# Text preparation and layer 0's patch work in another order, a bank of its own for the last feed-forward product, and another order at the end of the second scan

**Trace summary.** The page is one execution under the profiler, slowest core; times in us unless marked ns, Lnnn a source line. Parts: engine busy times, 40 slices in busy tenths (PEclk is TensorE's granted clock), DMA queues, the critical chain, the costliest instruction groups (busy, mean ns, idle before and its releaser), DMA issues. The chain is left out here.

```text
span 435.3 us, 10538 instructions; the slowest of 8 cores (426.2 to 435.3 us)
## 1 busy us (share of the span) xinstructions
PE 355.8 (82%) x4047; PEld 256.8 (59%) x4047; DVE 325.0 (75%) x757; ACT 225.5 (52%) x485; POOL 177.7 (41%) x198
## 2 busy tenths in 40 slices
PE   0077968988888989889989885998989976969896
PEld 0064746976667977678867674464655543545353
DVE  2584777788788987888858788888999887793222
ACT  1322895676776958877568653266633313230230
POOL 5115352215561233632154521653778754561100
PEclk9997995899998999999989999898999996898976
DMA  6779905434357096350710210000000000000001
GB/s 146 200 199 248 217 4 147 116 98 108 145 148 201 8 137 211 94 146 2 139 15 2 64 33 10 2 1 0 2 0 3 2 0 0 2 0 2 0 0 46
DMA packets 18707, 31.53 MB, mean 72 GB/s; under 512 B 3274, under 2 KB 12209, under 8 KB 18402
## 3 DMA queue, kind: packets, MB, share of 16 engines
q1 hardware_dynamic: 18078, 29.24, 27.2%
q10 hardware_dynamic: 388, 1.24, 1.2%
q0 software_dynamic: 192, 0.39, 0.3%
HBM read 30.25 MB, written 0.50 MB: 71 GB/s over the span
## 5 line engine op out<-in xcount | busy, mean ns | idle before, releaser
L1256 POOL TENSOR_TENSOR shift<-key_bias,neg_max 128x384 bf16<-128x384 bf16 x64 | 53.0, 858 | 66.2 <-DVE neg_max L1056 66.2
L2078 POOL TENSOR_TENSOR y<-y,products 128x328 f32<-128x328 f32 x48 | 60.3, 1257 | 45.4 <-DVE products L1999 41.4
L1798 ACT ACTIVATE decay<-dt,a_neg 128x326 f32<-128x326 f32 x48 | 27.0, 565 | 48.5 <-DVE factors L2016 47.9
L1550 PE MATMUL quad<-u,wC 128*128 128x328 f16 (+1 forms) x240 | 45.2, 323 | 8.2 <-DVE products L1999 8.2
L1550 PE MATMUL quad<-u,wB 128*128 128x328 f16 (+1 forms) x240 | 43.7, 315 | 2.1 <-DVE products L1982 2.1
L1999 DVE TENSOR_TENSOR products<-quad,factors 128x656 f32<-128x656 f32 x45 | 36.8, 817 | 8.6 <-PE quad L1550 8.5
L2016 DVE TENSOR_TENSOR_SCAN factors<-decay,products 128x328 f32<-128x328 f32 x48 | 39.9, 831 | 0.1
L1550 PEld LDWEIGHTS quad<-u,wC 128*128 128x128 f16 (+1 forms) x240 | 22.3, 102 | 25.0 <-DVE products L1999 13.9
L1056 DVE TENSOR_REDUCE neg_max<-txt_scores 128x6 f32<-128x768 f32 x32 | 29.1, 950 | 9.0 <-PE txt_scores L651 9.0
L881 ACT ACTIVATE probsT<-txt_scores 128x768 f32<-128x768 f32 x32 | 25.9, 809 | 17.7 <-PE txt_scores L668 16.8
L1550 PEld LDWEIGHTS quad<-u,wB 128*128 128x128 f16 (+1 forms) x240 | 24.3, 101 | 14.5 <-DVE products L1982 2.4
(11 more groups left out here) (317 smaller groups left out, 890.7 us busy)
## 6 DMA issues: line engine op xcount, KB each, us to landing
w_raw<-in_w SPq DMA_DIRECT2D x12, 192.0 KB
w_raw<-in_w SPq DMA_DIRECT2D x4, 576.0 KB
stage<-in_wB SPq DMA_DIRECT2D x12, 192.0 KB
tok_w<-in_tok_w SPq DMA_DIRECT2D x2, 1152.0 KB, 11.9
stage<-in_wC SPq DMA_DIRECT2D x12, 192.0 KB
w_qkv_raw<-in_wqkv SPq DMA_DIRECT2D x9, 240.0 KB
tok_xT<-in_tok_xT SPq DMA_DIRECT2D x2, 912.0 KB, 15.0
w_raw<-in_w SPq DMA_DIRECT2D x4, 384.0 KB
```

What stands on the lines that cost most here:

```text
L1256: nc.gpsimd.tensor_tensor(shift[:, r], key_bias[:, g % B:g % B + 1, :].to_broadcast([P, 3, S]), neg_max[:, r].unsqueeze(2).to_broadcast([P ...
L1550: last = nc.tensor.matmul(bank[:, 0:W2T], w[0:r, piece, a, at], u16[0:r, j, b, :], start=(k == 0), stop=(k == len(PASSES) - 1))
L1798: nc.scalar.activation(decay[:, n % 2, :, 1:], dt[:, j, segment(n)].rearrange("p (s t) -> p s t", s=2)[:, :, 1:], ACT.Exp, scale=a_neg[:, ...
L2078: nc.gpsimd.tensor_tensor(total, total, cstate_of(m), ALU.add).then_inc(s_acc, 1)
```

**Starting point.**

| what | before |
|---|---|
| median of 3 executions | 436.5 us (436.14 to 438.46) |
| profiled execution, its own time | 437.07 us |
| its span, slowest core (core 4) | 435.3 us |
| spans of the 8 cores | 426.2 to 435.3 us |
| granted clock of core 4, mean | 0.932 |
| PE, DVE, ACT, POOL busy | 355.8, 325.0, 225.5, 177.7 us |
| 0 to 33.8 us: PE, DVE, ACT busy | 8.97, 18.46, 8.70 us; DMA share 0.73 |
| 33.8 to 71 us: PE, DVE, ACT busy | 29.11, 25.40, 24.19 us; clock 0.83, DMA share 0.65 |

**Computes.**

```python
def tok(x, gamma, beta, W, b):                 # 36 patch rows of 3840
    tokens = patchify(shifted_concat(x), 16)
    return layernorm(tokens, gamma, beta) @ W + b

def txt(ids, mask, ...):
    h = layer_norm(emb_word[ids] + emb_pos, emb_ln_s, emb_ln_b)
    for l in range(4):
        q, k, v = (heads(h @ W[l] + b[l]) for W, b in ...)
        a = band_attention(q, k, v, mask)      # 12 heads of 16, window +-64
        h = layer_norm(h + a @ Wo[l] + bo[l], ln1_s[l], ln1_b[l])
        f = gelu(h @ W1[l] + b1[l])
        h = layer_norm(h + f @ W2[l] + b2[l], ln2_s[l], ln2_b[l])
    return h

def ssm(x, ...):                               # causal convolution, then a scan, state of 16
    u, v = split(x @ Wi + bi); u = conv4(u)
    dt = softplus(u @ Wdt + bdt); Bt = u @ WB + bB; Ct = u @ WC + bC
    s = s * exp(dt * A) + dt * Bt * u;  y = sum(Ct * s) + D * u
    return (y * sigmoid(v)) @ Wo + bo

h = concat([tok(x, ...), txt(x_txt, mask, ...)], axis=1)
h = h + ssm(layernorm(h), ...)
return h + slot_experts(layernorm(h), ...)     # two softmaxes over 32 slots, 8 experts with gelu
```

**Patch.**

- SyncE: the rows that the first layer and the patch work need are no longer issued behind the embedding's loads at once: the queue first waits until the four gathers of text rows have landed, and the patch rows' load comes behind layer 0's feed-forward weights.
- DVE, start: the statistics and norms of the four embeddings are spread between the steps of the first sample; the last one's norm comes after the first scores have been reduced.
- ACT and DVE, layer 0: the high halves of the feed-forward weights come before the sample loop, the low halves one step earlier than before, the patch rows' means before the loop and squares and variances spread over it, the high half of the first scan weights one step earlier. The product of the variance is written over the squares and no longer over the rows.
- DVE, all layers: `image.add` comes ahead of `make_low(…, 1)` and `x_low`.
- PE: the last feed-forward product of the program goes to bank 4 and doesn't wait for bank 6.
- PE, second scan: `back_T3` comes a unit later, and the last unit's product and the six `keep_busy` products come ahead of `back_x`.

```diff
 
+    def wait_gathered(self, engine):
+        for u in range(B):
+            engine.wait_ge(self.gathered[u], 16)
+
     def wait_mask(self, engine):
...
         self.acc, self.sums = sb("tok_acc", [P, 2, D]), sb("tok_sums", [P, IMG_EXTRA + 2])
+        self.mult = sb("tok_mult", [P, WF], F16)
         self.b_row, self.ones = sb("tok_b", [1, D]), sb("tok_ones", [1, P])
...
 
-    def row_buffers(self, sb):
-        self.rows, self.mult = sb("tok_x", [P, 2, WF]), sb("tok_mult", [P, WF], F16)
+    def row_buffer(self, sb):
+        self.rows = sb("tok_x", [P, 2, WF])
 
...
 
-    def variance(self, dve):
-        vector = self.nc.vector
-        for k in range(2):
-            r = self.part(k)
-            dve.wait_ge(self.squared, k + 1)
-            vector.tensor_tensor_reduce(self.rows[0:r, k], self.sq[0:r, k], self.mult[0:r], 1.0 / PD, 0.0,
-                                        ALU.mult, ALU.add, self.var[0:r, k:k + 1]).then_inc(self.var_steps, 1)
-        dve.wait_ge(self.var_steps, 2)
-        vector.tensor_scalar(self.var_eps[:], self.var[:], EPS, None, ALU.add).then_inc(self.var_ready, 1)
+    def variance(self, dve, k):
+        vector, r = self.nc.vector, self.part(k)
+        dve.wait_ge(self.squared, k + 1)
+        vector.tensor_tensor_reduce(self.sq[0:r, k], self.sq[0:r, k], self.mult[0:r], 1.0 / PD, 0.0,
+                                    ALU.mult, ALU.add, self.var[0:r, k:k + 1]).then_inc(self.var_steps, 1)
+        if k == 1:
+            dve.wait_ge(self.var_steps, 2)
+            vector.tensor_scalar(self.var_eps[:], self.var[:], EPS, None, ALU.add).then_inc(self.var_ready, 1)
 
     def wait_rows_read(self, engine):
-        engine.wait_ge(self.var_steps, 2)
+        engine.wait_ge(self.squared, 2)
 
...
         with ExitStack() as before_gelu:
-            image.row_buffers(lambda name, shape, dt=F32: before_gelu.enter_context(nc.sbuf_tensor(name, shape, dt)))
+            image.row_buffer(lambda name, shape, dt=F32: before_gelu.enter_context(nc.sbuf_tensor(name, shape, dt)))
         fT, fT16 = sb("fT", [P, 2, NF * S]), sb("fT16", [P, 2, 2, NF * S], F16)
...
         def ffn2_out(w):
+            if w == L * B - 1:
+                return bank[4][:, 0:D]
             return bank[0 if w % B == 1 else 6][:, 0:D]
...
                 embed.load(sp, consts, s_id, q_scale)
-                image.load_rows(sp)
+                embed.wait_gathered(sp)
                 weights.load_attn_rows(sp, 0)
...
                 weights.load_ffn(sp, 0)
+                image.load_rows(sp)
                 weights.load_ffn_rows(sp, 0)
...
                         pe.wait_ge(f_g, 2 * w)
-                    else:
+                    elif w < L * B - 1:
                         pe.wait_ge(f_c, w - (u == 2))
...
                         act.wait_ge(f_2, B * l)
-                        weights.ffn_high(act, l, 1)
+                    else:
+                        weights.ffn_high(act, 0, 0)
+                    weights.ffn_high(act, l, 1)
                     if l == 1:
...
                             high_qv(g + u + 2)
-                        if l == 0 and u == 0:
-                            weights.ffn_high(act, 0, 0)
-                        if l == 0 and u == 1:
-                            image.squares(act)
-                        if l == 0 and u == 2:
-                            ssm_weights.make_high(act, 0)
                         if u == 2 and l < image.N_BATCHES:
...
                         if l == 0 and u == 0:
-                            weights.ffn_high(act, 0, 1)
+                            image.squares(act)
                         if u == (0 if l else 1) and l + 1 < L:
...
                             ssm_weights.make_high(act, 2 * l - 1)
-                        if l and u == 1:
+                        if u == 1:
                             ssm_weights.make_high(act, 2 * l)
...
                 embed.statistics(dve, H, 0)
-                embed.statistics(dve, H, 1)
+                weights.first_attn_low(dve, 0)
                 embed.normalised(dve, H, 0, f_h)
-                embed.normalised(dve, H, 1, f_h)
-                weights.first_attn_low(dve, 0)
                 weights.first_attn_low(dve, 1)
                 x_low(0)
-                embed.statistics(dve, H, 2)
-                embed.statistics(dve, H, 3)
+                embed.statistics(dve, H, 1)
                 dve.wait_ge(s_nkp, 1)
...
                 nc.vector.tensor_scalar(pad_row[:], no_keys[0:1], float(N_PAD), None, ALU.mult).then_inc(s_valid, 1)
+                embed.normalised(dve, H, 1, f_h)
                 low_k(0)
+                halves_q(0)
+                embed.statistics(dve, H, 2)
+                x_low(1)
                 embed.normalised(dve, H, 2, f_h)
-                halves_q(0)
-                x_low(1)
-                embed.normalised(dve, H, 3, f_h)
-                low_k(1)
                 negative_max(0, 0)
                 negative_max(0, 2)
+                low_k(1)
+                embed.statistics(dve, H, LAST)
                 for l in range(L):
...
                         ffn_norm(g - 1)
+                    if l == 0:
+                        image.mean(dve, 0)
+                        image.mean(dve, 1)
+                        embed.normalised(dve, H, LAST, f_h)
                     if l == 1:
...
                         negative_max(g + u + 1, 2)
+                        if l == 0 and u:
+                            image.variance(dve, u - 1)
                         if u:
...
                             attention_norm(g + u - 1)
-                        if l == 0 and u == 0:
-                            image.mean(dve, 0)
-                        if u == (0 if l else 1):
+                        if u == 0:
                             weights.ffn_low(dve, l, 0)
-                        if u == (1 if l else 2):
+                        if u == 1:
                             weights.ffn_low(dve, l, 2)
...
                             halves_q(g + u + 2)
-                        if l == 0 and u == 0:
-                            image.mean(dve, 1)
-                        if u == (0 if l else 1):
+                        if u == 0:
                             weights.ffn_low(dve, l, 1)
-                        if l == 0 and u == 2:
-                            image.variance(dve)
                         if u == 1 and l:
...
                     ffn_norm(g + 1)
-                    if l + 1 == L:
+                    if l < image.N_BATCHES:
+                        image.add(dve, bank[5], l)
+                    else:
                         image.finish(dve, bank[5], bank[7])
...
                         gelu_low(g + 3)
-                    if l < image.N_BATCHES:
-                        image.add(dve, bank[5], l)
                     ffn_residual(g + 2)
...
                 pool.wait_ge(s_zero, 2)
-                for u in range(B):
+                for u in range(B - 1):
                     embed.rstd(pool, u, half)
...
                         ffn_rstd(g - 1)
+                    else:
+                        embed.rstd(pool, LAST, half)
                     if l == 1:
...
                             pe.wait_ge(F["lo"], 1)
-                        back = {4: (back_op, 0), 5: (back_op, 1), 13: (back_T,), 15: (back_logits,), 17: (back_token_logits,), 22: (back_T3,)}
+                        back = {4: (back_op, 0), 5: (back_op, 1), 13: (back_T,), 15: (back_logits,), 17: (back_token_logits,), 23: (back_T3,)}
                         front = {6: (front_dt, 0), 7: (front_dt, 1)}
...
                             unit_products(m)
+                        if last_pair:
+                            unit_products(ALL_UNITS)
                         if not first:
+                            keep_busy(pb[7], 6)
                             back_x(j - 1)
...
                         scan_steps(j, j == 0, j == NPAIR - 1)
-                    unit_products(ALL_UNITS)
-                    keep_busy(pb[7], 6)
                     for seg in range(2):
```

**After the run.** Run time went down by 0.84%.

| what | before | changed |
|---|---|---|
| median (12 executions each, taking turns on the same chip) | 438.2 us (436.1 to 440.4) | 435.5 us (431.4 to 438.0) |
| ratio | 1 | 0.9916, 95% interval 0.9889 to 0.9943 |
| span of the profiled execution, slowest core | 435.3 us (core 4) | 432.3 us (core 5) |

What follows compares the result with a forecast made beforehand. Text encoder chain across PE, ACT, DVE and POOL until about 270 us, then a DVE-paced scan and serial tail; -1.8 -2.0 -1.5 -4 +1.5 +1.4 -1.3 = -7.7 takes 436.5 to 428.8 us, range 423.5 to 434.0.

Steps and rivals of the forecast that it cites:

- layer 0's reordered work: Layer 0: weight and square work moved into idle time -1.5, w2's low half earlier -4, first scan piece's high half +1.5.
- The scan's end: End of second scan: last output product, put ahead of back_x, lets the gate finish sooner; back_x still costs 2.5 us: -1.3.
- The start: Start of the kernel: loads held back until the gathers land, -1.8 us, and DVE's embedding statistics spread over later steps, -2.0.
- Holding the patch rows' loads back: Start: with competing loads held until the gathers land, DVE begins the embedding at about 15.5, not 17.26 us: -1.8 us.
- Interleaving the embeddings with the first sample's steps: Start, DVE: first key projection about 1.3 us earlier and the first maxima another 0.9: -2.0.
- PE's wait of 3.26 us before the feed-forward products: Layer 0: wait and slow 20 products blamed on w2's late low half; bringing it one step earlier gives -4.
- At the scores: Layer 0: PE waits for probabilities behind ACT's weight or square work; moving that into 4 idle us gives -1.5.
- the way to the other side: Slower case: loads behind the gathers land 4 us later, out projection at half clock (+3.8): 439 us; slower 0.05.
- Layers 1 to 3: Layers 1 and 2: DVE waits for the patch sum's input, so x_low is late: +0.7 each, +1.4 in the sum.
- The own bank of the last product: Last product can start earlier, but DVE is busy with the norm of the sample before until 269.7: 0.

**Why the prediction was right in direction and too large.**

**Outright: the kernel is faster (438.2 to 435.5 us, ratio 0.9916, 0.9889 to 0.9943) because of its start; the rest of the change, taken alone, brings nothing.** With the start's loads and DVE order put back and everything else as changed, the ratio was 1.003 (1.0001 to 1.0059). With only the loads put back it was 0.9940, with only DVE's order put back 0.9943. Beside the 1.003 each half alone brings 0.9% and both together 1.1%: either of them gives most of the gain, and the second adds little.

The forecast was 428.8 us. The step that failed is layer 0's reordered work, priced at -4.0 us net; it measured +1.0 us behind the earlier start and -1.1 us with the start as before. The scan's end, priced at -1.3 us, brought no gain either.

**The start, forecast at -3.8 us: right mechanism, priced too small (5.9 us).** Holding the patch rows' loads back was to bring the first embedding step 1.8 us forward; it was 2.3 us (16.4 to 14.1, mean of eight cores). Interleaving the embeddings with the first sample's steps was to bring 2.0; up to the first maximum it was 3.6 (16.6 to 13.0 us).

**Layer 0, forecast at -4.0 us net: the largest miss, 5 us.** From the first maximum to the layer's last reciprocal the stretch did not shrink from 42.8 to 39 us but grew to 43.8.
- The forecast read PE's wait of 3.26 us before the feed-forward products, and their 2.29 us at half clock, as both caused by the late low half of w2. The low half now ends some 7 us ahead of the products, so it was one of several waits that end close together: PE then stands 1.12 us there for `xT`, the low half of the transposed input that DVE makes, and on core 5 the 20 products still take 2.32 us at half clock (0.50). With the start as before it is the same (1.12 us, then 2.27 us on core 0), so neither the early start nor the late low half makes them slow; what does is not shown. At the scores PE waited 0.90, 0.49 and 0.84 us on core 4 before, and waits once, 1.06 us for DVE's `q`, on core 5 of the changed kernel: 1.2 us less, where 1.5 were forecast.
- With the start as before, layer 0's reordering is worth 1.1 us (42.8 to 41.7), and this is gone by layer 3 (171.7 to 173.6 us from there).
- The earlier start also brought engines to their data before it was there. On core 0 the gathers' wait issues layer 0's attention rows 0.9 us later and its feed-forward weights no later, since the patch rows no longer stand ahead of them, but layer 1's attention weights 4.9 us and the first patch batch 5.5 us later, and `tok_mult` at 21.5 us in place of 8.7. The patch means now stand in front of sample 1's maximum, and two of eight cores wait 3.4 and 3.2 us for `tok_mult`. In the prediction late loads were only a part of the way to the other side, and no term of the sum.
- Not in the prediction at all: PE stops for 1 to 4 us in the middle of a run of products, on five of eight cores, with nothing to wait for but its next instructions; on core 0 it runs at half clock after it, as core 0 before does from 40 to 45 us without a stop. It goes on 1.2 to 1.7 us after the end of an instruction packet, at each of the 23 such stops in the profiles. When layer 1's attention weights and all later loads were held back until 43 us, so that the DMA engines were idle when PE came there, no core stopped at these places. Full engines alone do not do it: before, and with only DVE's start order put back, the engines are as full (share 1.04 to 1.06 on core 0) and no core stops there, as PE comes there at 39 to 46 us and not at 34 to 37. So at these places it takes both, loads that fill the engines and a PE that comes early. By the Trainium skill, "Runtime: NRT & Kernel Launch", section "Instruction fetch mechanics", a sequencer fetches its next block of 256 instructions over a DMA queue of its own while it executes the present one. The trace agrees: the instruction queue moved 0.52 MB in 32 packets, 16 KB each, and the two places lie 124 products and 135 weight loads apart. The same section calls the cost of a block boundary mostly hidden. At these two places this holds before the change and with idle engines, and does not hold with engines at a DMA share of 0.99 (4.06 us). Elsewhere two cores of before stop as well, for 1.1 and 1.3 us near 113 us.
- These stops and waits do not account for the whole 5 us: without the stops, with layer 1's weights held back, layer 0's stretch took 41.8 us (mean) and not 39, and the ratio stayed at 0.9917, since layer 1 to 2 then took 58.5 us in place of 57.9.

**Layers 1 to 3, forecast at +1.4 us: about right.** The patch sum ahead of `x_low` makes DVE wait 1.43 us for its products at the end of layer 2. Layer 1's reciprocal to layer 2's went from 57.0 to 57.9 us on the median core, and back to 57.0 on every core with the sum put back. The three stretches together grew by 0.9 us (means), and by 1.8 to 2.0 us in the three kernels with all or part of the start put back. The own bank of the last product, forecast at 0, is not seen: from layer 3's reciprocal to the scan it is 46.5 us before and after.

**The scan's end, forecast at -1.3 us: no gain, +0.4 us by the medians and +1.6 by the means.** The step was that the last unit's product leaves the queue behind `back_x` and everything behind it moves up. It does: the second out projection starts 99.0 us after the first scan instruction, and not 100.3 (medians). But its 16 products then took 6.5 us in place of 3.84, at a granted clock of 0.51 (1.2 GHz) and not 1.00. The six busy products that had stood right before them now stood before `back_x`. During `back_x`'s small products the granted clock on core 5 was 1.00, with PE busy for 2.10 of 2.50 us, and right behind them it fell. With the busy products behind `back_x` the projection took 4.8 us but started at 100.5; with the old order put back, 4.2 us from 101.9. From the first scan instruction to the end these four kernels took 136.4 to 136.9 us by the medians, 135.7 (before) to 137.4 us (changed) by the means, and with the old order put back the ratio was 0.9917, the same as with the new. The prediction priced the projection at half clock at +3.8 us (it was 2.7), saw it as the unlikely side, and took only the gain into the sum.

The terms as measured, means of eight cores: -2.3 and -3.6 at the start, +1.0 in layer 0, +0.9 in layers 1 to 3, +1.9 to the last residual and -0.2 behind it: -2.3 us, and -3.1 us on the slowest core (433.0 to 429.9), beside -3.7 by the ratio.

What stays open: why the stretches of layer 0 to 1 and of layer 2 to 3 differ by up to a microsecond between kernels that are alike there, why the 20 feed-forward products run at half clock in either order, and what holds the instruction packet back. That it starts late and is not itself slow is shown by its times; that full engines are one reason, by the run without them; but with nearly idle engines one core of that run stopped for 2.0 us at 218 us all the same.

**What to carry to other kernels.**

When several waits end within a microsecond of each other, the gain from taking one away is what the next one leaves: read the whole group of engines there, not the longest idle time. When a stage is made to start earlier, put beside every load that it needs the time at which it lands, and count the instruction stream of a busy engine among these loads. A reordering that moves low-activity products into the place before a long float32 product is priced with that product at both clock levels.

**What the runs showed of the hardware that was not expected.**

- PE can stand 1 to 7 us in the middle of a run of independent products. In layer 0 this happened at the same places of the program, whatever the time was: behind the sixth of 15 products, behind the fifteenth of 16, 124 products further, and once (1.09 us) another 124 products further. At the first two places it was seen with the DMA engines full or just emptied, and on none of 8 cores with them idle; but one core stopped for 2.0 us at 218 us with a DMA share of 0.01.
- PE goes on 1.2 to 1.7 us after the packet of an instruction block has ended. Such a packet took 0.9 to 1.5 us of a DMA engine in 21 of 23 stops, and 2.3 and 2.6 us in two, so that the wait lies ahead of it: in the longest stop (6.88 us) it began to move 4.1 us after PE had stopped.
- Holding loads back for the gathers leaves DMA engines unused: on core 0 their share from 14 to 18 us is 0.30 in place of 0.81 before, and the load of the first patch batch is issued at 36.4 us in place of 30.9.
